# Eight staging buffers for the adjacency load, and three pieces of side traffic changed

**Profiler page.** The page is one execution under the profiler, slowest core; times in us unless marked ns, Lnnn a source line. Parts: engine busy times, 40 slices in busy tenths (PEclk is TensorE's granted clock), DMA queues, the critical chain, the costliest instruction groups (busy, mean ns, idle before and its releaser), DMA issues. The chain is left out here.

```text
span 1433.6 us, 26764 instructions
## 1 busy us (share of the span) xinstructions
PE 1308.9 (91%) x10793; PEld 1039.7 (73%) x10793; DVE 927.2 (65%) x2957; ACT 488.8 (34%) x802; POOL 72.2 (5%) x94
## 2 busy tenths in 40 slices
PE   1889667999999999999999999999799999899996
PEld 0445333555588888888888888887587778788885
DVE  3889862879466666545354444442887777987874
ACT  2634333444122222246776763112233331000000
POOL 0200010000000000001001000110000000000000
PEclk9999897999999999999999999999999999999998
DMA  8677777777311100111111112112011100111110
GB/s 248 225 259 249 286 270 271 248 239 242 129 34 45 35 30 16 49 65 45 31 39 37 31 46 104 41 36 91 23 34 34 34 27 16 45 45 38 38 36 23
DMA packets 94095, 137.35 MB, mean 96 GB/s; under 512 B 10480, under 2 KB 53264, under 8 KB 92688
## 3 DMA queue, kind: packets, MB, share of 16 engines
q1 hardware_dynamic: 90432, 120.24, 25.6%
q0 software_dynamic: 1376, 15.03, 2.8%
q10 hardware_dynamic: 2160, 0.34, 0.1%
HBM read 108.01 MB, written 27.56 MB: 95 GB/s over the span
## 5 line engine op out<-in xcount | busy, mean ns | idle before, releaser
L1567 PE MATMUL ps<-RR,GH 128*128 128x264 f16 (+1 forms) x3072 | 687.6, 275 | 6.3 <-DVE GH L996 2.7
L1567 PE MATMUL ps<-RR,AT 128*128 128x264 f16 (+1 forms) x3072 | 687.6, 275 | 0.0
L1567 PEld LDWEIGHTS ps<-RR,GH 128*128 128x128 fp8e4 x3072 | 300.6, 98 | 49.9 <-issue 4.4
L1567 PEld LDWEIGHTS ps<-RR,AT 128*128 128x128 fp8e4 x3072 | 300.6, 98 | 43.5
L1549 PE MATMUL ps<-RR,AT 128*128 128x512 f16 x1024 | 249.0, 389 | 0.0
L1639 PE MATMUL ps<-RR,AT 128*128 128x256 f16 x2048 | 241.5, 274 | 0.4 <-DVE T L859 0.4
L1639 PEld LDWEIGHTS ps<-RR,AT 128*128 128x128 fp8e4 x2048 | 201.6, 98 | 31.7 <-issue 0.7
L1334 ACT ACTIVATE AT<-ps 128x1024 uint8<-128x1024 bf16 x128 | 130.5, 1024 | 190.5 <-PE ps L1525 190.5
L650 DVE TENSOR_SCALAR STG<-F1R,F2N 128x256 uint8<-128x256 f32 x640 | 174.8, 348 | 0.0
L1549 PEld LDWEIGHTS ps<-RR,AT 128*128 128x128 fp8e4 x1024 | 97.4, 100 | 97.8 <-issue 9.0
L1525 PE MATMUL ps<-IDB,STG 128*128 128x128 bf16 x1024 | 90.1, 228 | 81.2 <-DMA STG<-in_adj_dram 76.3
(11 more groups left out here) (213 smaller groups left out, 1004.1 us busy)
## 6 DMA issues: line engine op xcount, KB each, us to landing
STG<-in_adj_dram SPq DMA_DIRECT2D x256, 256.0 KB, 3.5
ra_s<-AT POOLq DMA_DIRECT2D x1, 4224.0 KB, 14.0
r_s<-AT POOLq DMA_DIRECT2D x1, 4224.0 KB, 23.0
RR<-r_s SPq DMA_DIRECT2D x2, 2112.0 KB, 8.1
ax_s<-EV SPq DMA_DIRECT2D x16, 256.0 KB, 3.8
RR<-ra_s POOLq DMA_DIRECT2D x1, 2112.0 KB, 12.9
RR<-ra_s SPq DMA_DIRECT2D x2, 1056.0 KB, 4.8
h_s<-AT POOLq DMA_DIRECT2D x1, 2048.0 KB, 8.5
```

The costliest lines, as they stand in the source:

```text
L1567: ins = pe.matmul(ps[banks[it][g]][:, 0:width], left(s, jb, it) if g else GHf[:, s % 2, o:o + D], right[jb // 16][:, jb % 16, g * width:(g ...
```

**Starting point.**

| | before |
|---|---|
| median of 3 runs | 1435.64 us |
| the profiled execution's own time | 1435.38 us |
| its span | 1433.6 us |
| TensorE matmul busy | 1308.9 us (91%) |
| VectorE busy | 927.2 us (65%) |
| ScalarE busy | 488.8 us (34%) |
| HBM read, written | 108.01 MB, 27.56 MB |
| mean granted TensorE clock | 0.983 |

**Computes.**

```python
h = jnp.maximum(_layernorm(x, axis=-1), 0.0)
x = x + _L0_gnn_ref(h, L0_gnn_h0, L0_gnn_a, L0_gnn_temp, adj, 1)
h = jnp.maximum(_layernorm(x, axis=-1), 0.0)
x = x + _L1_gnn_ref(h, adj, adj, L1_gnn_W_proj, L1_gnn_b_proj, L1_gnn_W_gcn, L1_gnn_b_gcn)
h = jnp.maximum(_layernorm(x, axis=-1), 0.0)
x = x + _L2_gnn_ref(h, L2_gnn_x2, adj, adj, L2_gnn_eps1, ..., L2_gnn_Wm, L2_gnn_bm)
h = jnp.maximum(_layernorm(x, axis=-1), 0.0)
x = x + _L3_gnn_ref(h, L3_gnn_input2, adj, L3_gnn_a1, L3_gnn_a2)
```

**Patch.** The four staging buffers of the adjacency pieces become eight: the four new ones lie in `BUF`, the space in which XIN, T4, WA, WB and ST32 live later. The state h is no longer stored to and loaded from HBM: x is loaded again in product "a", and ScalarE applies the norm and the relu with kept factors `HN`. The second half of RA is written by VectorE straight to its place; only the first half goes through HBM. R3 is stored in eight pieces of four tiles, each issued when a further three pairs of `adj` pieces have been kept. The f1 rows of strips 4 to 11 come in one transfer.

```diff
-        STG = sb("STG", [128, 4, 512])
...
+        BUF = sb("BUF", [128, 2048])
...
+        HN = sb("HN", [128, 2, T])
...
+        XIN = BUF[:, 0:768].rearrange("p (k i d) -> p k i d", i=2, d=D)
+        T4 = BUF[:, 768:1280].rearrange("p (k d) -> p k d", d=D)
+        WA, WB, ST32 = (BUF[:, 1280 + 256 * k:1536 + 256 * k].rearrange("p (i d) -> p i d", d=D) for k in range(3))
+        piece = lambda q: STG[:, q % 8, :] if q % 8 < 4 else BUF[:, (q % 8 - 4) * 512:(q % 8 - 3) * 512]
...
+        PUH = GH32[:, 0:16 * D].rearrange("p (t d) -> p t d", d=D)
...
-                if s * 16 + q >= 4:
-                    sp.wait_ge(sm("rows_used"), s * 16 + q - 3)
-                ld(STG[:, q % 4, :], adj[s * SW + it * D:s * SW + (it + 1) * D, c * 512:(c + 1) * 512], f"rows_in{q % 4}")
+                if s * 16 + q >= 8:
+                    sp.wait_ge(sm("rows_used"), s * 16 + q - 7)
+                ld(piece(q), adj[s * SW + it * D:s * SW + (it + 1) * D, c * 512:(c + 1) * 512], f"rows_in{q % 8}")
...
-            sp.wait_ge(sm("h_stored"), 16)
...
-                ld(XIN[:, s % 2, :, :], h_d[:, pair(s), :], f"xin{s % 2}")
+                ld(XIN[:, s % 2, :, :], xt[:, pair(s), :], f"xin{s % 2}")
...
+            sp.wait_ge(sm("rows_used"), 16 * S)
             load_h(0)
...
-            pool.wait_ge(sm("h_made"), 1)
-            ld(h_d[:, :, :], PX, "h_stored")
...
             pool.wait_ge(sm("ra_made"), 1)
-            ld(ra_d[:, :, :], PA, "ra_stored")
+            ld(ra_d[:, :, :], PA[:, 0:16, :], "ra_stored")
...
             pool.wait_ge(sm("r3_made"), 1)
-            for s in range(4, 12):
-                load_f1(s, 2)
-            pool.wait_ge(sm("ra_stored"), 16)
-            ld(RA[1], ra_d[:, 16:32, :], "R_in2")
-            ld(r3_d[:, :, :], PA, "r3_stored")
+            ld(F1L, f1row(0)[4 * SW:12 * SW].partition_broadcast(128).rearrange("p (s n) -> p s n", n=SW), "f1_in2")
+            for k in range(8):
+                pool.wait_ge(sm("at_ready"), 8 * 8 + 3 * k)
+                ld(r3_d[:, 4 * k:4 * k + 4, :], PA[:, 4 * k:4 * k + 4, :], "r3_stored")
...
+            v.did(stt(HN[:, 1, :], MVP[:, :, 0], -1.0, RSTDP, ALU.mult, ALU.mult))
...
-            def columns(src, g, weight):
-
-                hi, low = PA[:, :, RH * g:RH * g + D], PA[:, :, RH * g + D:RH * g + 2 * D]
-                v.do(tt(PU, src, BCAST(weight), ALU.mult))
-                v.do(ts(hi, PU, 1.0 / LO, None, ALU.mult))
-                v.do(stt(low, hi, -LO, PU, ALU.mult, ALU.add))
-
-            extras(lt(16), lt(17))
+            def columns(src, g, weight, homes):
+
+                for h, home in enumerate(homes):
+                    t = slice(16 * h, 16 * h + 16)
+                    hi, low = home[:, :, RH * g:RH * g + D], home[:, :, RH * g + D:RH * g + 2 * D]
+                    v.do(tt(PUH, src[:, t, :], BCAST(weight[:, t]), ALU.mult))
+                    v.do(ts(hi, PUH, 1.0 / LO, None, ALU.mult))
+                    v.do(stt(low, hi, -LO, PUH, ALU.mult, ALU.add))
+
+            homes_a, homes_3 = (PA[:, 0:16, :], RA[1]), (PA[:, 0:16, :], PA[:, 16:32, :])
...
                         act.wait_ge(sm("ra_made"), 1)
-                        act.wait_ge(sm("h_stored"), 16)
                     elif s == 9:
                         act.wait_ge(sm("r3_made"), 1)
                     elif s == 11:
-                        act.wait_ge(sm("r3_stored"), 16)
+                        act.wait_ge(sm("r3_stored"), 128)
...
+                act.wait_ge(sm(f"xin{s % 2}"), 16 * (s // 2 + 1))
+                for it in range(2):
+                    h = XIN[:, s % 2, it, :]
+                    ins = A(h, h, ACT.Relu, bias=HN[:, 1, 2 * s + it:2 * s + it + 1], scale=HN[:, 0, 2 * s + it:2 * s + it + 1])
+                ins.then_inc(sm("ha_ready"), 1)
                 evacuate("a", s, 0, BANKS_A[0])
...
-                    pe.wait_ge(sm(f"rows_in{q % 4}"), s * 64 + 16 * (q // 4 + 1))
-                    rows = STG[:, q % 4, :].bitcast(BF16).rearrange("p (c two) -> p c two", two=2)
+                    pe.wait_ge(sm(f"rows_in{q % 8}"), s * 32 + 16 * (q // 8 + 1))
+                    rows = piece(q).bitcast(BF16).rearrange("p (c two) -> p c two", two=2)
...
-                        pe.wait_ge(sm(f"R_in{min(c8 // 2, 2)}"), 16)
+                        if c8 < 4:
+                            pe.wait_ge(sm(f"R_in{c8 // 2}"), 16)
+                        else:
+                            pe.wait_ge(sm("ra_made"), 1)
```

More of the change, by code:

```diff
@@ L88 @@
 SEMAPHORES = """
-y_in x2_in xin0 xin1 x_in vec_in w_in rows_in0 rows_in1 rows_in2 rows_in3 rows_used at_ready consts_made
+y_in x2_in xin0 xin1 x_in vec_in w_in rows_in0 rows_in1 rows_in2 rows_in3 rows_in4 rows_in5 rows_in6 rows_in7 rows_used at_ready consts_made
 ranges_made ranges_all scales_made rx_high rx_wide rx_ready var_made rstd_made h_made f1_done f1_ps f1t_made scores_made
-maxima_made maxima_all exps_wanted exps_made coefs_made ra_made r3_made h_stored f1_stored ra_stored r3_stored
-f1_in0 f1_in1 f1_in2 f1_in3 f1_in4 f1b_stored compared v_code prod_x ax_ready ax_high ax_stored0 ax_stored1 R_free R_in0 R_in1 R_in2 taken
+maxima_made maxima_all exps_wanted exps_made coefs_made ra_made r3_made ha_ready f1_stored ra_stored r3_stored
+f1_in0 f1_in1 f1_in2 f1_in3 f1_in4 f1b_stored compared v_code prod_x ax_ready ax_high ax_stored0 ax_stored1 R_free R_in0 R_in1 taken
 prod_a ev_a ev_free_a feat_ready hi_a rb_ready feat_stored rb_stored Rb_free
@@ L151, in build @@
         F1R = sb("F1R", [128, 2, SW])
-        XIN = sb("XIN", [128, 3, 2, D])
+        BUF = sb("BUF", [128, 2048])
         EV = sb("EV", [128, 2 * RW])
-        T4 = sb("T4", [128, 4, D])
-        WA = sb("WA", [128, 2, D])
-        WB = sb("WB", [128, 2, D])
         ST16 = sb("ST16", [128, 2, 512], F16)
-        ST32 = sb("ST32", [128, 2, D])
         WP = sb("WP", [128, D])
@@ L192, in build @@
         MVP = arena(51456, 8 * T, F32).rearrange("p (t k) -> p t k", k=2)
-        VARP, RSTDP = arena(51712, 4 * T, F32), arena(51840, 4 * T, F32)
+        VARP, RSTDP = arena(51712, 4 * T, F32), HN[:, 0, :]
         PX = nodes(arena(64512, 16384, F32))
@@ L223, in build @@
         BG, BM, A1R, ONES = (ROWS[:, k, :] for k in range(4))
-        FT = T4[0:T, 0, :]
+        FT = ST16[0:T].rearrange("p i c -> p (i c)").bitcast(F32)[:, 0:D]
         F1T = T4[:, 0, 0:T]
@@ L238, in build @@
         f1_d = [dram(f"f1_{k}", [T, D]) for k in range(2)]
-        h_d, feat_d, x1_d, xb_d, xc_d = (dram(n, [128, T, D]) for n in ("h_s", "feat_s", "x1_s", "xb_s", "xc_s"))
+        feat_d, x1_d, xb_d, xc_d = (dram(n, [128, T, D]) for n in ("feat_s", "x1_s", "xb_s", "xc_s"))
         ax_d = dram("ax_s", [128, S, 2, 2, D])
-        ra_d = dram("ra_s", [128, T, RW], F16)
+        ra_d = dram("ra_s", [128, 16, RW], F16)
         rb_d = dram("rb_s", [128, 16, 512], F16)
@@ L310, in _ @@
             load_ra(1)
-            sp.wait_ge(sm("h_stored"), 16)
+            xt = tile_rows(x)
             def load_h(s):
@@ L337, in _ @@
             sp.wait_ge(sm("feat_stored"), 16 * S)
-            xt = tile_rows(x)
             h0t = tile_rows(h0)
@@ L658, in code @@
                         n = 2 if 4 <= s < 12 else s % 2
-                        dve.wait_ge(sm(f"f1_in{n}"), 128 if n == 2 else 16 * (s // 2 + 1 if s < 4 else s // 2 - 3))
+                        dve.wait_ge(sm(f"f1_in{n}"), 16 if n == 2 else 16 * (s // 2 + 1 if s < 4 else s // 2 - 3))
                         if s == LATE:
@@ L699, in _, with extras @@
                 v.did(ts(TBLt[:, :, k + 1], lt(17), c, None, ALU.mult))
-            def extras(va, vb):
+            def extras(va, vb, homes):
                 VV = LT[:, 20:24, :]
@@ L715, in extras @@
                     c = RH * (q // 2) + 256 + 3 * (q % 2)
-                    v.did(dve.tensor_copy(PA[:, :, c:c + 3], E16[:, q, :, :].rearrange("p k t -> p t k")))
+                    for h, home in enumerate(homes):
+                        v.did(dve.tensor_copy(home[:, :, c:c + 3], E16[:, q, :, 16 * h:16 * h + 16].rearrange("p k t -> p t k")))
                 v.sync()
-            def columns(src, g, weight):
-                hi, low = PA[:, :, RH * g:RH * g + D], PA[:, :, RH * g + D:RH * g + 2 * D]
-                v.do(tt(PU, src, BCAST(weight), ALU.mult))
-                v.do(ts(hi, PU, 1.0 / LO, None, ALU.mult))
-                v.do(stt(low, hi, -LO, PU, ALU.mult, ALU.add))
-            extras(lt(16), lt(17))
+            def columns(src, g, weight, homes):
+                for h, home in enumerate(homes):
+                    t = slice(16 * h, 16 * h + 16)
[4 more added lines that the diff above has]
+            homes_a, homes_3 = (PA[:, 0:16, :], RA[1]), (PA[:, 0:16, :], PA[:, 16:32, :])
+            for w in (0, RH):
+                v.did(dve.memset(RA[1][:, :, w + 262:w + 263], 1.0))
+                v.did(dve.memset(RA[1][:, :, w + 263:w + 264], 0.0))
+            dve.wait_ge(sm("v_code"), 8)
+            extras(lt(16), lt(17), homes_a)
```

(13 more changed lines are left out.)

**After the run.** Faster: a run takes 2.7% less time than it did.

The kernel after takes 1397.11 us (median of 4 runs, 1395.88 to 1397.46), the kernel before in the same runs 1435.84 us (1435.4 to 1437.71): a ratio of 0.9726 with a 95% interval of 0.9709 to 0.9743, 38.7 us less.

What follows compares the result with a forecast made beforehand. TensorE was taken to bound the first product, held up by the adjacency load under side traffic. Nearly all of 35.8 us back, a few us more, 4 us off: 38 us saved, 1398 us, range 1384 to 1420.

Steps and rivals of the forecast that it cites:

- two terms of its sum: First product: 35.8 us missing in four disturbed stretches, and a few us from the state's store and the small stores.
- undisturbed stretch: First product, 120 to 140 us: TensorE sets the pace, 146 instructions in 20 us, some 17.5 us a strip; loads keep up.
- four disturbed windows of 20 us: First product where side traffic is on: 261 instructions missing against 146 each, 35.8 us, nearly all expected back.
- A few us more: Gain expected from the state's store and the small stores, beside the 35.8 us; only "a few" was said.
- three tight handshakes: First product: VectorE must finish the last right side before strip 9, its last piece land about 7 us after issue; 4 us off.
- extra ScalarE work of the second product: Second product: the added ScalarE work was claimed to cost nothing.
- The rival: First product: queued loads delay store pieces to 23.0 us, VectorE and strip 11 wait; 1440 us; slower got 0.05.

**Why the prediction was right.**

The forecast of 1398 us was met at 1397.11 us. Its mechanism, that TensorE loses time in the first product by waiting for the adjacency load and gets it back, is shown: the wait for the load fell from 43.4 us (60 to 385 us, before) to 2.9 us (60 to 345 us, after), and the last matmul of the first product starts at 340.7 instead of 382.1 us. That the number came so close is luck in part: two terms of its sum were off by some 9 us each, in opposite ways, as told below.

The main cause is the deeper staging; the smaller side traffic is the lesser part. With eight buffers and all side traffic of before the kernel took 1414.91 us against 1441.32 us of the kernel before on the same chip, 0.9811 of the time (26.4 us). With the smaller traffic and four buffers it took 1426.74 us, 0.9915 (14.6 us by the medians, 8 to 16 us by the interval). Both together have 0.9726. What the buffers give is mostly reserve, pieces that lie ready while a transfer is slow: with eight buffers but never more than four loads under way the ratio was 0.9771, and with six buffers 0.9750, where the 27 waits of 31.8 us that four buffers have shrank to 4 waits of 4.0 us. A piece is used in 1.09 us and its load takes about 3.6 us (median), so four pieces leave at most 0.8 us to spare. A single 256 KB store between two loads was enough to use that up; each buffer more adds 1.09 us.

The prediction point by point:

- In an undisturbed stretch TensorE sets the pace and the loads keep up, so time is lost only where side traffic is on. This is the step that was wrong in part. The stretch that was read, 146 instructions in 20 us, was the best one. Before the change the quiet stretch from 260 to 320 us has 415 instructions, 138 per 20 us, and the kernel after has 444 there, 148. With four buffers and the smaller traffic a strip's own 256 KB store was followed 4 to 5 us later by waits for the load of 0.8 to 1.2 us, behind each of the four such stores from 260 to 330 us. The last third of the first product came down from 107.4 to 100.7 us; eight buffers with the old traffic do the same (100.7), the smaller traffic with four buffers does not (110.8).
- In four disturbed windows of 20 us (140 to 180 and 200 to 240 us) 261 instructions, 35.8 us, are missing, and nearly all come back. The four windows gained 2 + 30 + 81 + 79 = 192 instructions, 26.3 us at the same rate. The window from 140 to 160 us has 81 instead of 79: the load no longer holds TensorE there, but VectorE does, with a wait of 5.9 us for an addition that stands behind the building of the first right side. Before the change six waits for the load between 60 and 140 us, 7.0 us in all, brought TensorE to this addition just as it was made (its wait for it was 0.2 us, to 146.65 us); without them it is there 5 us sooner, and VectorE, which starts the addition at 146.87 us, takes all of that back. This was not foreseen.
- A few us more come from the state's store and the small stores; the sum leaves 6.2 us for them (38 + 4 - 35.8). The rest of the gain is 41.4 - 26.3 = 15.1 us, and it made up for the window above. Little of it is the state's store: the wait of 4.2 us for the load that ended at 86.9 us, right behind that store (78.0 to 86.5 us), gave way to one of 2.8 us for VectorE's sums of the scores. The last third of the first product, where no right side is stored, gave 6.7 us.
- 4 us go off for three tight handshakes, the last right side's among them. None of the named handshakes shows: the eight pieces of its store land 5.3 to 11.6 us after issue, the last one after 5.3, and ScalarE, which overwrites that space, has no wait for the store or for VectorE in the first product. TensorE waits 0.5 us for ScalarE's copy, as it did before. The 3.5 us that were lost lie behind the first product; the cause is open.
- The extra ScalarE work of the second product costs nothing. This holds: from the last matmul of the first product to the first of product "1" it is 471.3 us before and 471.2 after.
- The rival, in which eight queued loads crowd out the paced stores and the kernel takes 1440 us, is refuted: it had each piece land after 23.0 us, and the slowest took 11.6 us.
- The prediction did not divide the gain between buffers and traffic. With eight buffers kept, one store of the last right side in place of eight paced pieces made TensorE wait 9.2 us at once in the trace, though the time, 0.9743 (0.9718 to 0.9767), does not part from that of the kernel after. Half of the first right side by HBM again cost 6.6 us (0.9772).

How much more the two parts do together than each alone is open: by the ratios they add up (1.9% and 0.85% against 2.7%). In the traces, laid over each other by equal work of TensorE, the stretch of the first product in which the two right sides are stored got shorter by 13.7 us with the smaller traffic alone, by 6.3 us with eight buffers alone and by 29.5 us with both. The runs with one part alone were on a chip on which the kernel before is 5.5 us slower, and no trace shows where those lie. VectorE's work in halves is in every kernel of the runs above, and what it does alone was not measured.

The Trainium skill, "Perfetto Trace Analysis", section "Identifying Performance Opportunities", says that the same gap repeating on the engine that should be saturated can mean that there is not enough space for the next tile, the buffer count among the reasons. The trace agrees: with the smaller traffic and four buffers TensorE had 27 waits for the same load, 31.8 us, with the same traffic and eight buffers 3 waits, 2.9 us.

**What to carry to other kernels.**

Count a load's reserve in time: buffers times the time one of them feeds the engine, less the load's time from issue to landing. Here four buffers left 0.8 us and six 2.9 us (6 x 1.09 - 3.6), and six brought the ratio from 0.9915 to 0.9750, where eight have 0.9726. Read the pace from the whole of a quiet stretch, not from its best window. And when waits are taken away, ask of every other engine at what time it is ready: one that was ready just in time before becomes the next wait.

**What the runs showed of the hardware.**

A long wait can cost more than its length, for TensorE came back at the lower of its two clocks. In the kernel after, behind the 5.9 us for VectorE, eight wide matmuls took 3.59 us; in quiet stretches they take 1.89 us:

```profile
147.35 3.59 PE L1562 MATMUL ps<-RR,AT 128*128 128x512 f16 x8 [5.91 <-DVE EV L616]
150.73 1.06 PE L1538 MATMUL ps<-IDB,STG 128*128 128x128 bf16 x8
```

The window has 67 instructions less than its neighbour (81 against 148), 9 us of TensorE's work, while TensorE was idle for 6.4 us of it; the granted clock was 0.83 there. The 27 waits with four buffers, the longest 5.3 us, left the granted clock at 0.91 or above in the 20 us windows from 60 us on; with eight buffers and the old traffic it fell to 0.66 in the window of the longest wait, 9.7 us.

Large transfers in one piece left the load little. Before the change the 4224 KB store of the last right side went out at 204.57 us and took 23.0 us, right behind the 2112 KB reload of the first right side (12.9 us). The two are 6.5 of the 8.4 MB that were moved from 204 to 228 us (349 GB/s). The 1.9 MB left for everything else are 79 GB/s, and the load needs about 240 (4.19 MB a strip in 17.5 us). The six loads issued from 203.7 to 227.7 us took 17.1 us to land (median; the longest 22.4), and between 207.8 and 227.0 us TensorE got one piece:

```profile
216.27 0.61 PE L1525 MATMUL ps<-IDB,STG 128*128 128x128 bf16 x4 [8.45 <-DMA STG<-in_adj_dram]
...
227.04 0.58 PE L1525 MATMUL ps<-IDB,STG 128*128 128x128 bf16 x4 [6.75 <-DMA STG<-in_adj_dram]
```

Eight buffers with the same traffic did not change the 23.0 us; without the reload ahead of it the store took 20.0 us. The Trainium skill, "DMA: Bandwidth & Descriptors", section "Queues, rings and completion order", says that each transfer engine takes turns, packet by packet, between the queues that have work. The trace fits that: from 200 to 230 us GpSimd's queue, which has that store and the reload, moved 6.96 MB in 469 packets, and SyncE's, which has the loads, 2.89 MB in 1593, so a packet of the first carried about eight times as much. The runs do not show the turns themselves.
